# Row order of the query and key stacks: part first or dimension first

## What was changed

Stack row 16 t + d (pairing t of six, dimension d) becomes row 6 d + t, in `qs` and `ks` alike. One stacking DMA therefore writes partitions t, t + 6, t + 12, ..., t + 90 instead of 16 neighbours. The two rows behind the 96 stay where they are. With `STACK` = 96 and `len(KPARTS)` = 6:

```diff
@@ stack(eng, m, rows, done)
                 for t in rows:
                     if kind[t] == part:
                         eng.wait_ge(ready[m], n)
-                        eng.dma_start(dst[HD * t:HD * (t + 1), b, HC * c:HC * (c + 1), tokens(m)],
+                        eng.dma_start(dst[t:STACK:len(KPARTS), b, HC * c:HC * (c + 1), tokens(m)],
                                       parts[:, buf, PART[part], cols]).then_inc(done[m], 16)
```

## What the kernel has to compute

```python
q = (x @ w_q.T).reshape(b, s, H, HD)          # H = 16 heads, HD = 16, s = 512
k = (x @ w_k.T).reshape(b, s, H, HD)
q = _apply_rope(q, cos, sin)
k = _apply_rope(k, cos, sin)
att = jnp.einsum('bqhd,bkhd->bhqk', q, k) / jnp.sqrt(HD)
att = jax.nn.softmax(att, axis=-1)
y = jnp.einsum('bhqk,bkhd->bqhd', att, v).reshape(b, s, H * HD)
x = _layernorm(x + y @ w_o.T)
...
top1 = jnp.argmin(losses, axis=0)             # losses of 8 autoencoders, for each sequence
...
x = _layernorm(x + base + adapter_out)
```

## Baseline

| what | us |
|---|---|
| time, median of 3 runs | 229.43 (228.99 to 229.44) |
| profiled execution, span of its slowest core (core 2) | 227.3 |
| spans of the 8 cores | 223.6 to 227.3 |
| busy on that core: TensorE / VectorE / ScalarE / GpSimd | 199.4 / 144.4 / 121.9 / 62.4 |
| share of the chain that ended last: TensorE / VectorE / DMA / ScalarE | 63% / 14% / 8% / 5% |

### One profiled run, no edit

The page is one execution under the profiler, slowest core; times in us unless marked ns, Lnnn a source line. Parts: engine busy times, 40 slices in busy tenths (PEclk is TensorE's granted clock), DMA queues, the critical chain, the costliest instruction groups (busy, mean ns, idle before and its releaser), DMA issues.

```text
span 227.3 us, 4251 instructions; the slowest of 8 cores (223.6 to 227.3 us)
## 1 busy us (share of the span) xinstructions
PE 199.4 (88%) x1573; PEld 135.3 (60%) x1574; DVE 144.4 (64%) x327; ACT 121.9 (54%) x261; POOL 62.4 (27%) x76
## 2 busy tenths in 40 slices
PE   7896595599999799899999999999998989999990
PEld 2552491476754344564467856459666755999870
DVE  3696368346776966888873598885495440258345
ACT  2246135324888887785554647567564688203110
POOL 2147417707366865550100000100000110012003
PEclk9999678576999999999699999999999999999998
DMA  6949968120018959749600000000000001000102
GB/s 103 277 116 125 240 133 131 13 71 1 1 44 130 221 89 116 82 73 150 107 1 3 0 2 4 0 4 0 1 3 1 3 0 49 0 0 4 46 0 92
DMA packets 16088, 13.86 MB, mean 61 GB/s; under 512 B 3666, under 2 KB 14867, under 8 KB 16003
## 3 DMA queue, kind: packets, MB, share of 16 engines
q1 hardware_dynamic: 15588, 12.09, 30.3%
q0 software_dynamic: 480, 1.51, 3.0%
HBM read 6.12 MB, written 1.05 MB: 32 GB/s over the span
## 4 chain that ended last, share of the span: by engine, by line
PE 63%; DVE 14%; DMA 8%; ACT 5%; issue 4%; SPq 2%; POOL 1%; DVEq 0%; ACTq 0%
PE work L1058 25%; PE ps_o L1058 13%; PE ps_s L1058 11%; PE ps_m L1058 11%; DVE mx L798 5%; DMA ks<-parts 5%; ACT pr L569 3%; DMA trig<-sinT 3%; PE work L1176 1%; DVE x L875 1%; ACT parts L562 1%; DVE xraw L926 1%; POOL rstd L523 1%; SPq L377 1%; DVE bn L860 1%
## 5 line engine op out<-in xcount | busy, mean ns | idle before, releaser
L798 DVE TENSOR_REDUCE mx<-ps_m 128x1 f32<-128x512 f32 x128 | 85.7, 687 | 44.4 <-PE ps_m L1058 43.1
L569 ACT ACTIVATE pr<-ps_s 128x512 f32<-128x512 f32 x128 | 74.7, 599 | 43.0 <-PE ps_s L1058 41.9
L1058 PE MATMUL ps_m<-ks,qs 96*128 96x512 bf16 x128 | 52.5, 411 | 12.3 <-DMA ks<-parts 9.2
L1058 PE MATMUL ps_s<-qs,ks 98*128 98x256 bf16 x256 | 50.7, 282 | 3.7 <-ACT pr L569 3.3
L523 POOL TENSOR_TENSOR rstd<-ve,mhalf 128x1 f32<-128x1 f32 x16 | 8.5, 550 | 113.6 <-DVE ve L870 113.6
L1058 PEld LDWEIGHTS ps_s<-qs,ks 98*128 98x128 bf16 x256 | 18.2, 100 | 24.2 <-ACT pr L569 11.7
L1058 PE MATMUL ps_o<-pr,vs 128*17 128x256 f32 x512 | 30.7, 380 | 0.0
L1058 PE MATMUL work<-xt,wqkv 128*128 128x512 f32 (+1 forms) x60 | 26.3, 503 | 2.0 <-ACT xt L562 1.4
L1058 PEld LDWEIGHTS ps_m<-ks,qs 96*128 96x128 bf16 x128 | 13.2, 103 | 20.7 <-issue 9.9
L1058 PEld LDWEIGHTS ps_o<-pr,vs 128*17 128x17 f32 x512 | 13.4, 97 | 14.3 <-issue 4.8
L1058 PE MATMUL work<-x1T,wenc 128*128 128x256 f32 x96 | 17.3, 307 | 0.0
(11 more groups left out here) (134 smaller groups left out, 250.7 us busy)
## 6 DMA issues: line engine op xcount, KB each, us to landing
ks<-parts SPq DMA_DIRECT2D x22, 128.0 KB, 4.9
qs<-parts SPq DMA_DIRECT2D x12, 128.0 KB, 5.0
qs<-parts SPq DMA_DIRECT2D x21, 64.0 KB, 2.7
xraw<-xT SPq DMA_DIRECT2D x4, 256.0 KB, 5.0
x<-x SPq DMA_DIRECT2D x1, 1024.0 KB, 7.6
out<-x SPq DMA_DIRECT2D x4, 256.0 KB, 2.2
turning<-wup SPq DMA_DIRECT2D x1, 520.0 KB
x<-encT POOLq DMA_DIRECT2D x1, 512.0 KB, 7.7
```

The costliest lines, as they stand in the source:

```text
L569: nc.scalar.activation(pr[:, i % PR_RING, k % 2, 2 * (k // 2):2 * (k // 2) + 2, :], ps_s[:, k % 2, :, :], ACT.Exp, scale=float(HD) ** -0.5 ...
L798: nc.vector.tensor_reduce(mx[:, h // HC, k % 2, h % HC:h % HC + 1], ps_m[:, k % 2, :], AX_X, ALU.max).then_inc(mx_st, 1)
L1058: return nc.tensor.matmul(dst, lhsT, rhs, start=first, stop=last, skip_group_check=True)
```

## Timing with the edit

New time over old: 0.9769, so faster.

| | kernel before | changed kernel |
|---|---|---|
| time, median (lowest to highest of the compared runs), us | 229.21 (228.97 to 229.44) | 224.09 (223.29 to 224.12) |
| ratio, 95% interval | | 0.9769 (0.9740 to 0.9797) |
| profiled execution, slowest core, us | 227.3 (core 2) | 222.2 (core 5) |
| profiled execution, median core, us | 226.2 | 218.9 |

The ratios, but not the medians, leave out executions in which half of the chip's cores ran disturbed: here one of the changed kernel at 243.01 us (224.05 us is the median of the other three), and further on 223.59 and 224.15 us of the kernel with every second row, 223.16 us of the one with weights rounded later, and two each over 242 us of the one with the second sequence alone and of the kernel before beside it. 229.21 - 224.09 = 5.1 us; by the ratio, 2.31% of 229.21 is 5.3 us, with 4.7 to 6.0 us as its interval.

What follows compares the result with a forecast made beforehand. The prediction took the stacking of keys to bound the kernel's start. Gains of 2.2 + 2.0 = 4.2 us for its two key copies gave 229.4 - 4.2 = 225.2 us, range 222.8 to 228.4.

Steps and rivals of the forecast that it cites:

- The slow stacking of keys bounds the start, at two places.: Kernel start: the chain ends twice in a key copy, 6.08 and 5.45 us; TensorE idles 9.2 us in two waits.
- The packets are slow because 16 neighbours crowd few entrances.: Key copies while draining: engines fully occupied at 125 and 123 GB/s, queueing at few SBUF entrances; 320 GB/s over 128 partitions.
- The rival: Key copies: packets slow from reading or copying inside SBUF at all; 231.4 us in total, slower given chance 0.09.
- its second half: Copies of one stack: wider stride makes them collide on every entrance, each last copy landing 1 us later; slower 0.09.
- Issue sets the pace afterwards, 218 GB/s.: Stacking copies after the change: packets queue far less, until issuing 128 KB per 601 ns limits them to 218 GB/s.
- 2.8 + 2.1 = 4.9 us: Last copies of both stacks: landing nearer 3.3 us than 6.08 or 5.45 us gains at most 4.9 us.
- The two terms counted within it: Two key copies on the chain: expected gains of 2.2 and 2.0 us, 4.2 us in all.
- The work between the two copies may not move up in full.: Between the two key copies: ScalarE's and GpSimd's work may lag, one reason to count 4.2 us instead of 4.9.
- The number.: Whole kernel: 225.2 us predicted, range 222.8 to 228.4; faster given chance 0.80.
- Later stacks bring nothing.: Stacks after the first two: off the chain, so their faster copies gain nothing.

## Looking back

### Why the prediction was right, and where its bound failed

The main cause: each stacking copy from SBUF to SBUF wrote 16 neighbouring partitions, and DMA writes reach these through only four entrances of SBUF. One entrance serves four neighbouring partitions and, by the map that the copies below bear out, the four that lie 32 further. DMA engines that write through one entrance share about 24 GB/s. With copies run alone, 128 KB each, one entrance took 24 GB/s, two took 50, and four took 91 (rows 4 apart) and 90 (rows 20 apart). Spread over every sixth partition a key copy lands in 2.4 us instead of 4.9, and the kernel takes 224.09 us for 229.21, ratio 0.9769 (0.9740 to 0.9797).

- *The slow stacking of keys bounds the start, at two places.* Right. With the new order for heads 0 to 7 of the first sequence alone (the first stack) the kernel took 225.90 us, for heads 8 to 15 alone (the second stack) 225.92 (229.27 before).
- *The packets are slow because 16 neighbours crowd few entrances.* Right, shown by the copies run alone, and by a kernel that writes every second row of 32 neighbours (8 entrances), which took 223.87 us, as fast as every sixth row (13 entrances). The rival, that reading or copying inside SBUF is slow in itself, falls: then four copies of 16 rows would have taken the same time at distances 1, 2 and 6, and they took 6.9, 4.4 and 4.2 us. So does its second half, that the wider stride makes the copies of a stack collide and land 1 us later.
- *Issue sets the pace afterwards, 218 GB/s.* Near: stretches moved 198 GB/s, in the kernel and alone, and the copies run alone were issued every 0.65 us, which is 202 GB/s.
- *The last copy can at best land in the 3.3 us of the quickest copy of before, so 2.8 + 2.1 = 4.9 us bound the gain.* This step failed. That quickest copy was itself crowded: the copies now take 2.3 to 2.8 us. The gain of 5.1 us lies above the bound, though only just (5.3 us by the ratio, interval 4.7 to 6.0). The two terms counted within it, 2.2 us for the first stack and 2.0 us for the second, were both too small: each stack alone gained 3.4 us by medians, and the first score matmul of the profiled executions came 3.6 us earlier in the median core (25.55 to 21.94), 3.1 us in the slowest (25.43 to 22.36).
- *The work between the two copies may not move up in full.* Right for the slowest core only. There the second stack was first issued 1.9 us earlier (33.11 to 31.22), in the median core 3.8 us earlier (33.56 to 29.74), about as much as the first matmul. ScalarE works in order, and before the second stack's parts it rounds the decoder weights, whose load from HBM landed at 26.5 to 29.1 us, depending on the core. With that rounding moved behind, the changed kernel took 222.44 us and TensorE's wait of up to 2.9 us for the values was gone, but it then waited longer for the second stack's key copies (3.7 to 4.9 us in two waits, for 0.7 to 2.4). The second stack was issued hardly earlier even so (29.6 for 29.7 us, median core); by the trace SyncE then still had the constants to issue.
- *The number.* 225.2 us came within 1.1 us, in part by luck: each term was over 1 us too small by the stack's gain alone, and the two gains together gave 5.1 us and not their sum of 6.8.
- *Later stacks bring nothing.* Right: the new order for the second sequence alone gave 228.91 us against 229.07, ratio 0.9997 (0.9985 to 1.0010), with copies that landed in 2.4 us.

How the gain runs through the kernel can be followed on line 1176, where TensorE first transposes maxima, just behind the first matmul on the second stack (1177 in the kernels with one stack alone), by the start of that instruction in each profiled execution:

| kernel | line 1176, median core / latest core, us | median core's span / slowest core's span, us |
|---|---|---|
| before | 43.1 / 43.6 | 226.2 / 227.3 |
| first stack alone | 39.8 / 40.9 | 222.0 / 223.7 |
| second stack alone | 38.9 / 39.7 | 221.9 / 223.3 |
| changed | 36.3 / 39.4 | 218.9 / 222.2 |
| changed, weights later | 36.2 / 37.2 | 217.9 / 219.5 |

Why the changed kernel's time fell by 5.1 us and not by more is only in part shown. In the profiled executions its median core gained 6.8 us at this line and 7.3 us at the end. Its latest core is 4.2 us ahead of the latest of before, and that core (core 5) is the slowest at the end, 5.1 us ahead of the slowest of before. The cores lie 4.7 us apart at this line (34.7 to 39.4), 1.5 us before. With the copies out of the way they follow the weight loads: the three cores in which ScalarE starts to round the decoder weights first (26.5 to 26.6 us) reach the line at 34.7 to 36.0, the three in which it starts last (28.4 to 29.1) at 37.5 to 39.4. In the kernel before it starts at 28.8 to 29.6 on every core.

One profiled execution overstates how far the cores part at the end. Over all compared executions the span of the median core fell from 225.2 to 219.5 us on average, by 5.7, and that of the slowest from 227.2 to 222.0, by 5.2. In the median core the gains of the two stacks alone, 2.7 + 2.7 us, add up to about the whole. In the slowest, which sets the metric, they are 3.0 + 3.0 for 5.2, and by the times 3.4 + 3.4 us for 5.1 (3.1 + 2.8 for 5.3 by ratios). By the ratios this surplus lies within the intervals, so it is not shown to be real.

### What to carry to other kernels

When DMA engines are fully occupied and yet move few GB/s, look at which partitions a copy writes, not at its bytes: 16 neighbours are the crowded case, and a distance of 2 already cures it if the consumer (here a contraction, to which row order is free) does not mind. The quickest instance in a trace is no floor for a copy if every instance suffers from the same crowding. Price the gain at the slowest core, and ask what in-order engine or load stands behind the wait that is taken away.

### What the runs showed of the hardware beyond that

- The DMA share reads as occupancy: four rows at distance 1 show a share of 0.24 to 0.28, about four engines' time, at 24 GB/s in all through one entrance, and the old order shows 1.09 to 1.15 at 123 to 139 GB/s. So time in which packets are held up counts in the share.
- In the slowest core of the changed kernel the granted clock fell to its lower level, 1.2 GHz, behind TensorE's idle stretch from about 27.8 to 30.7 us, and score matmuls took 0.65 us, where the kernel before ran the same stretch at 2.4 GHz (0.39 us). The kernel before had such a fall too, at its second wait for key copies (granted clock 0.51 from 38 to 40 us). Before first, then changed:

```profile
32.00:34.00 2.00, 2.00 (x16) 1.84 (x15) 1.83 (x4) 0.90 (x2) 1.02 (x1) 1.00 0.60 129
```

```profile
32.00:34.00 2.00, 2.00 (x10) 1.72 (x9) 1.19 (x2) 0.88 (x2) 1.26 (x2) 0.50 0.66 172
```

So a wait that is moved from one place to another can cost again by the clock: in this stretch TensorE was busy throughout in both, but got through 10 matmuls for 16. What this costs of the whole was not measured.
